# Two gated expert layers: pairs in the order of token blocks, all four experts' weights on chip, other places for the exponentials

**Profiler page.** How to read it: one execution, slowest core, us unless ns; L and a number is a source line. 1 busy time by engine, 2 the same in 40 slices (tenths; PEclk the granted TensorE clock), 3 DMA queues, 4 the chain that set the end, 5 groups by cost and what they waited for, 6 DMA issues and landing times. The chain is left out here.

```text
span 4542.7 us, 57930 instructions
## 1 busy us (share of the span) xinstructions
PE 3697.3 (81%) x20232; PEld 2121.7 (47%) x20232; DVE 3186.2 (70%) x6154; ACT 1466.2 (32%) x2017; POOL 1118.3 (25%) x1134
## 2 busy tenths in 40 slices
PE   5999999999947877889993873765778898993966
PEld 2333333333325555655662542654555555662643
DVE  3676667666769899986572177859899997392256
ACT  2555555555524211212331221213311221331321
POOL 1211111111100000037675510000000007676620
PEclk9999999999967887899996986876877899997988
DMA  3000000000034111111232276234311121232358
GB/s 131 10 29 20 10 29 29 20 10 29 19 120 158 56 47 38 56 39 52 86 91 53 78 260 230 69 101 154 104 38 38 47 66 36 74 88 35 91 179 289
DMA packets 270872, 352.97 MB, mean 78 GB/s; under 512 B 35204, under 2 KB 233220, under 8 KB 269572
## 3 DMA queue, kind: packets, MB, share of 16 engines
q1 hardware_dynamic: 153924, 176.98, 11.7%
q10 hardware_dynamic: 83904, 148.92, 9.9%
q0 software_dynamic: 32768, 23.36, 2.8%
HBM read 233.80 MB, written 115.35 MB: 77 GB/s over the span
## 5 line engine op out<-in xcount | busy, mean ns | idle before, releaser
L1093 PE MATMUL l_pu<-l_tt,l_w 128*128 128x512 f32 x2048 | 1037.0, 632 | 241.2 <-ACT l_hid L1248 213.7
L1105 PE MATMUL l_pd<-l_w,l_hid 128*128 128x256 f32 x4096 | 973.0, 382 | 4.1 <-ACT l_hid L1248 4.1
L1105 PEld LDWEIGHTS l_pd<-l_w,l_hid 128*128 128x128 f32 x4096 | 788.3, 193 | 335.2 <-issue 252.4
L1248 ACT ACTIVATE l_hid<-l_pu,l_b 128x512 f32<-128x512 f32 x512 | 348.5, 685 | 1272.0 <-PE l_pu L1093 1269.3
L370 DVE TENSOR_TENSOR at_pr<-at_ps,at_decay 128x1024 f32<-128x1024 f32 x512 | 603.8, 1217 | 192.2 <-PE at_ps L491 191.1
L298 ACT ACTIVATE at_ab<-at_pr 128x1024 f32<-128x1024 f32 x512 | 537.3, 1055 | 521.8 <-DVE at_pr L370 494.6
L1093 PEld LDWEIGHTS l_pu<-l_tt,l_w 128*128 128x128 f32 x2048 | 410.7, 204 | 556.5 <-issue 530.9
L1040 POOL DMA_INDIRECT l_g<-hs_rows,l_i_src x336 | 317.5, 945 | 143.9 <-issue 101.8
L491 PE MATMUL at_ps<-at_qr,at_kr 32*128 32x512 f32 x2048 | 318.0, 640 | 23.3 <-DVE at_pr L370 11.8
L985 POOL DMA_INDIRECT slots<-l_list,l_to x288 | 282.9, 982 | 190.5 <-DVE l_to L1565 103.4
L1155 PE MATMUL l_ph<-l_one_hi,l_one_lo 128*128 128x64 bf16 x3584 | 185.4, 228 | 148.6 <-DVE l_one_hi L1442 148.5
(11 more groups left out here) (320 smaller groups left out, 4344.3 us busy)
## 6 DMA issues: line engine op xcount, KB each, us to landing
l_tt<-tT ACTq DMA_DIRECT2D x132, 512.0 KB, 3.3
ys<-l_yst ACTq DMA_DIRECT2D x112, 512.0 KB
l_yb<-ys SPq DMA_DIRECT2D x112, 512.0 KB, 8.8
at_xt<-in_x SPq DMA_DIRECT2D x16, 1024.0 KB, 5.4
l_xt<-x SPq DMA_DIRECT2D x32, 512.0 KB, 4.0
tT<-l_xnT ACTq DMA_DIRECT2D x32, 512.0 KB, 4.3
l_xo<-x SPq DMA_DIRECT2D x32, 512.0 KB, 5.5
x<-at_xt SPq DMA_DIRECT2D x8, 1024.0 KB, 4.3
```

Of the source, the lines that this page charges most:

```text
L1093: ins = pe.matmul(ps_u[q % 2][:, :], w1[:, (k // 16) % 2, c, P * q:P * q + P], tt[:, s, c, :], start=(c == 0), stop=(c == KK - 1))
L1105: ins = pe.matmul(out, hid[:, k % 2, c, P * r:P * r + P], w2[:, q % 2, c, :], start=False, stop=(c == MB - 1), skip_group_check=True)
L1248: act.activation(hid[:, k % 2, q, :], ps_u[q % 2][:, :], ACT.Gelu, bias=b1[:, k // 16, q:q + 1]).then_inc(s_act, 1)
```

**Timings so far.**

| what | value |
|---|---|
| time, median of 3 runs | 4548.04 us |
| the profiled execution, its own time | 4544.47 us |
| its span | 4542.7 us |
| granted TensorE clock, mean | 0.891 |
| TensorE busy | 3697.3 us (81%) |
| VectorE busy | 3186.2 us (70%) |
| ScalarE busy | 1466.2 us (32%) |
| GpSimd busy | 1118.3 us (25%) |
| combines of the tail (l_xo), 448, both layers | 187.3 us |
| loads of tokens (l_tt<-tT) | 132 of 512 KB |
| loads of stored outputs (l_yb<-ys) | 112 of 512 KB |

**Computes.**

```python
def _forward(x, edge_index, W_gat, att_src, att_dst, b_gat, ln_gamma, ln_beta, W1, b1, W2, b2):
    h = (x_flat @ W_gat).reshape(M, HEADS, NUM_EXPERTS)              # 4 heads, 4 experts
    e = leaky_relu(a_src[src] + a_dst[dst], negative_slope=0.2)      # 1048576 edges and the loops
    ee = exp(e - segment_max(e, dst)[dst])
    alpha = ee / (segment_sum(ee, dst)[dst] + 1e-16)
    agg = segment_sum(h[src] * alpha[:, :, None], dst).reshape(M, 16) + b_gat
    scores = _layernorm(agg, ln_gamma, ln_beta).reshape(M, HEADS, NUM_EXPERTS).mean(1)
    topk_s, topk_i = top_k(scores, TOP_K)                            # 2 of 4
    w = softmax(topk_s, axis=-1)
    for ei in range(NUM_EXPERTS):
        g = where(topk_i == ei, w, 0.0).sum(-1)
        hh = gelu(x @ W1[ei] + b1[ei], approximate=False)            # 256 to 512
        out = out + g[..., None] * (hh @ W2[ei] + b2[ei])            # 512 to 256
    return out
```

**Patch.** Pairs go by blocks of tokens: four experts for block 0, then four for block 1. All weights are loaded once, at the start of the layer, and a block of tokens once instead of four times. The direct pairs are now all four experts of blocks 14 and 15, which no longer have stored outputs; their tokens have buffers of their own (`xd`). The stored outputs of a block lie together, 16 KB for each partition, and are loaded by one DMA of 2 MB where there were four (or three) of 512 KB. Three buffers instead of two take outputs on their way to DRAM. ScalarE's two exponentials move from quarters 60 and 100 to 72 and 96, TensorE's ranking from 72 to 88.

```diff
-IN_SCAN = 60
-IN_EXCHANGE = 72
-IN_MERGE = 100
+BP, BL, BD = (n // GE for n in (PRE_PAIRS, LOOPED, DIRECT))
+YB = 3
+IN_SCAN = 72
+IN_EXCHANGE = 88
+IN_MERGE = 96
...
-        w1 = sb("w1", [P, 2, KK, HID])
-        w2 = sb("w2", [P, 2, MB, C])
+        w1 = sb("w1", [P, GE, KK, HID])
+        w2 = sb("w2", [P, GE, MB, C])
...
-        yst = sb("yst", [P, 2, MTT, C])
+        yst = sb("yst", [P, YB, MTT, C])
...
-        TAIL_ORDER = [t for i in range(NBLK - DIRECT) for t in ((NBLK - DIRECT + i, i) if i < DIRECT else (i,))]
+        ys_v = ys.rearrange("e m c -> (e m c)").rearrange("(t p x) -> t p x", t=NBLK, p=P)
+        STORED = NBLK - BD
+        TAIL_ORDER = [d for i in range(DIRECT) for d in [("stored", t) for t in range(i * STORED // DIRECT, (i + 1) * STORED // DIRECT)] + [("direct", i)]]
...
-            for q in range(2):
-                sp.dma_start(w1[:, q, :, :], w["w1"][:, q, :, :]).then_inc(s_w[q], 16)
-                sp.dma_start(w2[:, q, :, :], w["w2"][:, q, :, :]).then_inc(s_w[q], 16)
+            sp.dma_start(w1[:, :, :, :], w["w1"]).then_inc(s_w, 16)
+            sp.dma_start(w2[:, :, :, :], w["w2"]).then_inc(s_w, 16)
...
+            for d in range(BD):
+                at = slice(MT * (STORED + d), MT * (STORED + d) + MT)
+                sp.dma_start(xd[:, d, :, :], x_in[at, :].rearrange("(t p) c -> p t c", p=P)).then_inc(s_xd, 16)
+            for t in range(STORED):
+                b = t % 3
+                if t >= 3:
+                    sp.wait_ge(s_out[b], 16 * (t // 3))
...
-                for q in range(GE - 1 if t >= NBLK - DIRECT else GE):
-                    sp.dma_start(yb[:, b, q, :, :], ys[q, at, :].rearrange("(t p) c -> p t c", p=P)).then_inc(s_tail[b], 16)
+                sp.dma_start(yb[:, b, :, :].rearrange("p r c -> p (r c)"), ys_v[t, :, :]).then_inc(s_tail[b], 16)
...
-                    act.dma_start(ys[k // 16, MT * t:MT * t + MT, :].rearrange("(t p) c -> p t c", p=P),
-                                  yst[:, k % 2, :, :]).then_inc(s_y[k % 2], 16)
...
+                    act.dma_start(ys_v[k // GE, :, MTT * C * e:MTT * C * e + MTT * C],
+                                  yst[:, k % YB, :, :].rearrange("p r c -> p (r c)")).then_inc(s_y[k % YB], 16)
...
+                    k, d, q = PRE_PAIRS + LOOPED + t, t // GE, t % GE
...
+                        ins = dve.scalar_tensor_tensor(xd[:, d, r, :], ps_d[r // 2][:, C * (r % 2):C * (r % 2) + C],
+                                                       gates[:, MTT * (STORED + d) + r, q:q + 1], xd[:, d, r, :], ALU.mult, ALU.add)
```

More of the change, by code:

```diff
@@ L726, in ffn_layer @@
             sb(k, [P, 1], I32) for k in ("n_round", "n_first", "n_rest", "n_unit", "n_all_units", "n_win", "n_next"))
-        w1 = sb("w1", [P, 2, KK, HID])
-        w2 = sb("w2", [P, 2, MB, C])
+        w1 = sb("w1", [P, GE, KK, HID])
+        w2 = sb("w2", [P, GE, MB, C])
         b1 = sb("b1", [P, GE, MB])
         b2 = sb("b2", [P, GE, C])
-        blank = sb("blank", [P, 512], BF16)
+        blank = sb("blank", [P, P], BF16)
         tt = sb("tt", [P, 2, KK, MT])
         hid = sb("hid", [P, 2, MB, MT])
-        yst = sb("yst", [P, 2, MTT, C])
+        yst = sb("yst", [P, YB, MTT, C])
         with ExitStack() as el:
@@ L793, in ffn_layer @@
             pay = sb("pay", [P, GF, JT])
+            tail = ExitStack()
+            yb = tail.enter_context(nc.sbuf_tensor(f"{tag}_yb", [P, 3, GE * MTT, C], F32))
+            xo = tail.enter_context(nc.sbuf_tensor(f"{tag}_xo", [P, 3, MTT, C], F32))
+            xd = tail.enter_context(nc.sbuf_tensor(f"{tag}_xd", [P, BD, MTT, C], F32))
+            tail.close()
             res = sb("res", [P, NT, ROWW])
[L795 to L798, removed]
             raw = sb("raw", [P, JT], I32)
@@ L849, in ffn_layer @@
         s_m128, s_rest = sem("m128"), sem("rest")
-        s_w = [sem("w0"), sem("w1")]
+        s_w = sem("w")
         s_t = [sem("t0"), sem("t1")]
-        s_y = [sem("y0"), sem("y1")]
+        s_y = [sem(f"y{k}") for k in range(YB)]
         s_up, s_act, s_down, s_ev, s_open, s_fill = (sem(k) for k in ("up", "act", "down", "ev", "open", "fill"))
@@ L862, in ffn_layer @@
         s_out = [sem(f"out{k}") for k in range(3)]
+        s_xd, s_outd = sem("xd"), sem("outd")
         s_comb = sem("comb")
@@ L969, in _ @@
             sp.sem_inc(s_turn, 1)
-            for k in range(2):
-                sp.wait_ge(s_y[k], n * (16 * LOOPED // 2) + 16 * PRE_PAIRS // 2)
+            for k in range(YB):
+                sp.wait_ge(s_y[k], n * (16 * LOOPED // YB) + 16 * ((PRE_PAIRS + YB - 1 - k) // YB))
                 sp.sem_inc(s_turn, 1)
[L973 to L976, removed]
+            for d in range(BD):
[5 more added lines that the diff above has]
+                    sp.wait_ge(s_out[b], 16 * (t // 3))
                 at = slice(MT * t, MT * t + MT)
                 sp.dma_start(xo[:, b, :, :], x_in[at, :].rearrange("(t p) c -> p t c", p=P)).then_inc(s_tail[b], 16)
-                for q in range(GE - 1 if t >= NBLK - DIRECT else GE):
-                    sp.dma_start(yb[:, b, q, :, :], ys[q, at, :].rearrange("(t p) c -> p t c", p=P)).then_inc(s_tail[b], 16)
+                sp.dma_start(yb[:, b, :, :].rearrange("p r c -> p (r c)"), ys_v[t, :, :]).then_inc(s_tail[b], 16)
         @block.gpsimd
@@ L1062, in _ @@
             pool.tensor_tensor(rstd2, var, nhalf, ALU.pow).then_inc(s_rstd, 1)
-            for i, t in enumerate(TAIL_ORDER):
-                pool.wait_ge(s_comb, i + 1)
-                pool.dma_start(x_out[MT * t:MT * t + MT, :].rearrange("(t p) c -> p t c", p=P), xo[:, i % 3, :, :]).then_inc(s_out[i % 3], 16)
+            for i, (kind, t) in enumerate(TAIL_ORDER):
+                if kind == "stored":
+                    pool.wait_ge(s_comb, i + 1)
+                    pool.dma_start(x_out[MT * t:MT * t + MT, :].rearrange("(t p) c -> p t c", p=P), xo[:, t % 3, :, :]).then_inc(s_out[t % 3], 16)
+                elif t % GE == GE - 1:
+                    pool.wait_ge(s_comb, i + 1)
+                    at = slice(MT * (STORED + t // GE), MT * (STORED + t // GE) + MT)
+                    pool.dma_start(x_out[at, :].rearrange("(t p) c -> p t c", p=P), xd[:, t // GE, :, :]).then_inc(s_outd, 16)
             for k in range(3):
-                pool.wait_ge(s_out[k], 16 * ((NBLK + 2 - k) // 3))
+                pool.wait_ge(s_out[k], 16 * ((STORED + 2 - k) // 3))
+            pool.wait_ge(s_outd, 16 * BD)
         @block.tensor
@@ L1084, in up @@
             def up(k, q, m):
[L1085 to L1089, removed]
+                t, e = k // GE, k % GE
+                s = t % 2
+                if q == 0 and e == 0:
+                    if k == 0:
+                        pe.wait_ge(s_w, 32)
+                    wait(s_t[s], m, 16 * BL // 2, 16 * (t // 2 + (2 if m is LAST else 1)))
                 if 4 * k + q >= 2:
@@ L1092, in up @@
                 for c in range(KK):
-                    ins = pe.matmul(ps_u[q % 2][:, :], w1[:, (k // 16) % 2, c, P * q:P * q + P], tt[:, s, c, :],
+                    ins = pe.matmul(ps_u[q % 2][:, :], w1[:, e, c, P * q:P * q + P], tt[:, s, c, :],
                                     start=(c == 0), stop=(c == KK - 1))
@@ L1102, in down @@
                 out = ps_d[r // 2][:, C * (r % 2):C * (r % 2) + C]
-                q = k // 16
                 for c in range(MB):
-                    ins = pe.matmul(out, hid[:, k % 2, c, P * r:P * r + P], w2[:, q % 2, c, :], start=False, stop=(c == MB - 1),
+                    ins = pe.matmul(out, hid[:, k % 2, c, P * r:P * r + P], w2[:, k % GE, c, :], start=False, stop=(c == MB - 1),
                                     skip_group_check=True)
@@ L1124, in _ @@
             for d in ps_d:
-                pe.matmul(d[:, :], blank[:, 0:P], blank[:, :], start=True, stop=True, skip_group_check=True).then_inc(s_open, 1)
+                for c in range(4):
+                    ins = pe.matmul(d[:, P * c:P * c + P], blank[:, :], blank[:, :], start=(c == 0), stop=(c == 3), skip_group_check=True)
+                ins.then_inc(s_open, 1)
             def turned(b):
@@ L1239, in wait, with load_tokens @@
                     act.sem_inc(s_go, 1)
[L1241 to L1244, removed]
+            def load_tokens(t):
+                act.dma_start(tt[:, t % 2, :, :].rearrange("p k l -> p (k l)"),
+                              tT[t, :, :, :].rearrange("p k l -> p (k l)")).then_inc(s_t[t % 2], 16)
             def gelu(k, q, m):
                 wait(s_up, m, 4 * LOOPED, 4 * k + q + 1)
[L1248 to L1252, removed]
+                act.activation(hid[:, k % 2, q, :], ps_u[q % 2][:, :], ACT.Gelu, bias=b1[:, k % GE, q:q + 1]).then_inc(s_act, 1)
+                if q == 3 and k % GE == GE - 1:
+                    t = k // GE + 2
+                    if m is None:
+                        act.wait_ge(s_tT[t % 2], 16 * (t // 2 + 1))
+                    if m is LAST:
                         return
```

(40 more changed lines are left out.)

**Effect.** Change in run time: -1.1%.

The changed kernel takes 4498.32 us, the median of 4 runs (4496.92 to 4501.21), against 4549.12 us for the kernel before in the same comparison. The ratio is 0.9889 with a 95% interval of 0.9871 to 0.9906, so about 50 us less.

The account below looks back on a forecast made before the run. It took GpSimd's scatters to end the loops and transfers at 334 GB/s with full DMA engines to pace the tails. Terms 14 + 19 + 12 = 45 us less gave 4502 us, range 4478 to 4528.

Parts of the forecast that it names:

- layer 1's loop: Loop beside the edge-row exchange in layer 1: ends about 4336 with GpSimd's scatters instead of 4350.5, 14 us less.
- The main cause: Both expert layers' loops: stopping ScalarE after 72 quarters instead of 60 moves 12 quarters, some 41 us, into TensorE's 68.2 us hole.
- Layer 0's loop: Same hole in layer 0, where TensorE was said to outlast the scatters by about 17 us: 18 to 20 us less.
- The second exponentials: End of layer 1's loop: they would come near 4305, before the last evictions; no separate gain in the sum.
- The tail's step: Tail of each layer: same bytes at 334 GB/s, 17 half-megabytes preloaded instead of 13, some 6 us a layer less.
- The feared loss: Tail: one 2 MB load spreads worse than four of 0.5 MB, 4 us more for each of 11 blocks a layer, about 4590 us.
- Four weights at the start: Start of the layer: four weights loaded instead of two cost 2.1 MB more, mostly hidden.

**Why the forecast came out right, and where its reasons didn't.**

The forecast was 4502 us, made of 14 us from layer 1's loop, 19 from layer 0's, and 6 from each tail. 4498 us was measured, with 15, 13.6, and 10.5 and 12.6 us. That the total came so close is in part luck: the loops gave 28.6 us where 33 were forecast, the tails 23.1 where 12 were.

**The main cause, and it was foreseen.** Each expert layer has a loop in which TensorE and ScalarE work on 24 pairs beside the exchange of edge rows. In it ScalarE, which works through its program in order, stopped for the scores of the edges so early that TensorE starved for 68 us. TensorE's work ended late, and with it came the second exponentials, which VectorE had awaited for 41.6 us and after which it closed the loop. Stopping 12 quarters later fills 36 us of the hole (32.5 us are left in layer 1), TensorE is done 30 us ahead of GpSimd's last scatter, and the scatters end the loop. The three places alone, put into the kernel before, took 4521 us (0.9937 of the time before): 29 of the 50 us. That the scatters are the new end was shown by moving them into a pause of GpSimd: the loops fell by another 18 to 20 us each, and the kernel to 4459 us.

**Layer 0's loop was mis-sized.** It was put at 18 to 20 us, since TensorE was busy for 25.91 us of a window of 40, which was read as work until 17 us behind the last scatter. But the loop ends within that window. The view of windows of the kernel before, cut at the loop's end (stretch, busy us and count of PE, PEld, DVE, ACT, POOL; clock, DMA share, GB/s):

```profile
2580.00:2606.60 26.60, 16.97 (x68) 12.54 (x66) 5.12 (x11) 7.57 (x11) 5.14 (x6) 0.89 0.18 60
2606.60:2620.00 13.40, 8.93 (x16) 3.79 (x17) 10.09 (x14) 3.73 (x5) 2.77 (x1) 0.71 0.96 315
```

8.93 us belong to the tail's first direct pairs. TensorE's last matmul of the loop ended 10.3 us behind the last scatter, and 10.5 us in layer 1; VectorE went on 20.0 and 20.2 us behind it. The two layers were alike, and layer 0 gave 13.6 us. Of the 20 us 2.5 stay, from the last scatter's end to VectorE's next work, and 3.8 us (2.7 in layer 1) are lost because the scatters end later, counted from the load of the slot table. The forecast took their schedule as unchanged. That layer 1's 14 us came out at 15 is luck in this respect: 5.7 us had been allowed for the last scatter to land.

The scatters come later in part because the last gather of edge rows does: VectorE read its rows 3.4 and 3.5 us after its start in the kernel before (layers 1 and 0), and 5.6 and 6.7 us in the changed one. With the hole left open in the new order that distance was 3.4 to 3.6 us. Neither the filled hole nor the size of the rows explains it alone: with the hole filled and outputs stored in rows of 1 KB it was 3.8 and 3.9 us in the new order of pairs, and 6.0 and 6.7 us in the old one. The cause stays open.

**The second exponentials were rightly given no term of their own.** With the other two places moved and this one left, the kernel took the same part of the time before (0.9937) as with all three. Alone, with TensorE still late, their move gave 10 us (0.9977).

**The tail's step failed.** The new order of pairs alone, with the three places as before, took 4529 us (0.9955), some 20 us less, and its loops were no shorter: the order acts in the tails. There the forecast took the transfers, at 334 GB/s with full DMA engines, as what paces the old tail, said that its bytes stay the same, and priced 2 MB more of preload at 6 us. The runs show another limit: the round of one buffer. In layer 1's tail of the kernel before, the chain of work that ended last goes from a store to a load, to the combines and to the next store (start us, us, what):

```profile
4414.07 8.15 DMA out<-l_xo
...
4425.63 9.34 DMA l_yb<-ys
...
4442.38 7.81 DMA out<-l_xo
...
4451.71 10.18 DMA l_yb<-ys
...
4469.79 8.15 DMA out<-l_xo
...
4480.22 9.46 DMA l_yb<-ys
```

A round takes about 27 us, in which three blocks get their turn. Larger rows in the old order brought the DMA share down to 0.87 and changed the time by 6 us in two layers (0.9987); a fourth buffer beside them, with no more preload and the same bytes, took the tails to 122.5 us, 19 to 23 us less (4507 us, 0.9902). With rows of 1 KB, as in the kernel before, a fourth buffer wasn't run.

In the changed order the larger rows carry nothing: with the outputs stored in rows of 1 KB again it took the same 4498 us. Rows and preload taken away together give back 4 to 5 us of a tail's gain of 11. What carries the rest isn't shown; two things remain. The two direct blocks have buffers of their own, so that 14 blocks instead of 16 take turns in the three, and the direct combines give VectorE work while these turn. And the tail moves fewer bytes, against the forecast: 36.7 MB between the gates and the last store where it had been 41.5, of which 2.1 MB are the preload and 2.6 MB five loads of tokens that fell out of the tail. The run without larger rows and preload moved 39.3 MB in 137.4 and 135.3 us, 286 to 290 GB/s, and the kernel before 288 to 290, so that bytes would account for that run too. No run put the direct blocks back into the three buffers, or the token loads back into the tail.

VectorE now waits for loads for 4.4 us in layer 1's tail, where it waited 25.7 us. The waits of the tail, first before:

```profile
DVE l_xo L1800 <- DMA l_yb<-ys: 25.7, 13, 5.2
```

and after:

```profile
DVE l_xd L1818 <- PE l_pd L1118: 10.5, 4, 6.0
DVE l_xo L1809 <- DMA l_yb<-ys: 4.4, 2, 2.4
```

VectorE has a large part in the new tail's pace: with 47 us of its combines left out, each tail fell by 18.5 us. It isn't alone in it, for with the fourth buffer in the old order the same combines took 122.5 us instead of 131 to 132.

**The feared loss didn't come.** One load of 2 MB for a block was named as the strongest way to a slower kernel. It lands in 9.7 us (median), where four of 512 KB, issued together, had a median of 8.8 us each, and cutting it into four again, in rows of 1 KB, left the time at 4498 us.

**Four weights at the start** were said to be mostly hidden, and are: from the first normalised tile to the first list of edges layer 1 takes 623.6 us before and 623.7 after, layer 0 623.1 and 625.3.

**What to carry to other kernels.**

Where an engine works through its program in order, the place of a wait in it is a setting of its own: read how long the engine that feeds on it stands, and move the wait back by as much work as fits, until another engine ends the stage. Full DMA engines in a stage do not prove that bytes pace it: when buffers take turns, add up one buffer's round (store, load, work) and compare it with the other work between its turns before pricing bytes. Cut a window at the end of a stage before reading an engine's busy time from it, or the next stage's work is counted in. And where a total comes out right, check its terms stage by stage, since two wrong ones can make it.

**What the runs showed of the hardware.**

With their share at 1.0 or a little over, the DMA engines moved 329 to 360 GB/s in tails where three quarters of the bytes went in packets of 1 KB (the kernel before, the same with half its combines, and the changed kernel with small rows), and 411 to 414 GB/s where the stored outputs, 24 of 41.5 MB, went in packets of 12 to 16 KB (the fourth buffer). The Trainium skill, DMA: Bandwidth & Descriptors, section Specifications, gives 512 B as the least transfer for line rate; by these windows rows of 1 KB stay 12 to 21% below longer ones, and the measurement decides. The number of buffers differs between these tails too, and its part in the rate wasn't separated.

The 24 scatters of a unit took 30.4 to 31.2 us from the first's start to the last's end where they stood last in the loop (the kernel before and the changed one), and 33.1 and 34.2 us where they were moved beside VectorE's sums, single ones up to 2.23 us where the longest had been 1.24. What held them there wasn't isolated.
